# A static pass over pairs of experts in the second expert layer, followed by a loop of 128-token units, with the routing reordered

**Trace summary.** How to read it: one execution, slowest core, us unless ns; L and a number is a source line. 1 busy time by engine, 2 the same in 40 slices (tenths; PEclk the granted TensorE clock), 3 DMA queues, 4 the chain that set the end, 5 groups by cost and what they waited for, 6 DMA issues and landing times.

```text
span 1066.4 us, 15030 instructions
## 1 busy us (share of the span) xinstructions
PE 894.1 (84%) x4351; PEld 604.9 (57%) x4364; DVE 456.0 (43%) x921; ACT 325.7 (31%) x803; POOL 304.1 (29%) x406
## 2 busy tenths in 40 slices
PE   3699998998996889679999898459999999999930
PEld 2233335776762448338777687237676776676620
DVE  3767777135559113823585233931111111111127
ACT  2567765045232210130353401112222222222223
POOL 1400000000213444500000001234555555555437
PEclk9699998999988796689999999568999999999975
DMA  9200000000064587300001003045878888887742
GB/s 281 105 1 0 1 1 1 0 2 0 2 246 188 184 296 216 132 4 36 2 1 40 1 1 102 2 170 190 291 267 290 278 280 281 286 278 271 246 175 82
DMA packets 56807, 139.41 MB, mean 131 GB/s; under 512 B 13289, under 2 KB 14137, under 8 KB 56769
## 3 DMA queue, kind: packets, MB, share of 16 engines
q1 hardware_dynamic: 45632, 126.29, 33.3%
q0 software_dynamic: 11136, 12.62, 5.0%
HBM read 129.68 MB, written 24.38 MB: 144 GB/s over the span
## 4 chain that ended last, share of the span: by engine, by line
PE 56%; DVE 13%; issue 11%; DMA 7%; POOL 7%; ACT 3%; POOLq 1%; SPq 1%; DVEq 1%; ACTq 0%
PE PS L810 13%; PE PS L1125 4%; PE PS L840 4%; PE PS L779 4%; PE PS L1142 4%; DMA XN<-tok_scratch,icur 3%; PE PS L1158 3%; POOL chosen_scratch L484 3%; PE PS L903 3%; PE PS L1007 2%; PE PS L892 2%; PE PS L893 2%; POOL XN L474 2%; DVE B L1369 2%; PE PS L922 2%
## 5 line engine op out<-in xcount | busy, mean ns | idle before, releaser
L1125 PEld LDWEIGHTS PS<-XN,later 128*128 128x128 f32 x1152 | 148.6, 200 | 41.4 <-issue 22.7
L1560 DVE COPY B<-PS 80x512 f32<-80x512 f32 x72 | 49.5, 687 | 264.5 <-PE PS L1142 264.5
L1125 PE MATMUL PS<-XN,later 128*128 128x80 f32 x1152 | 148.0, 283 | 2.6 <-ACT XN L711 1.6
L417 POOL TENSOR_TENSOR X<-X,BC 128x512 f32<-128x512 f32 x32 | 44.0, 1394 | 352.4 <-DMA BC<-in_L_ffn_beta_dram 202.7
L1142 PE MATMUL PS<-later,XN 128*80 128x512 f32 x288 | 136.0, 595 | 0.0
L719 ACT ACTIVATE XN<-PS,cols_sm 128x80 f32<-128x80 f32 x144 | 39.2, 323 | 238.6 <-PE PS L1125 238.6
L779 PE MATMUL PS<-ident,XN 80*128 80x80 f32 (+1 forms) x400 | 68.1, 298 | 34.2 <-DMA XN<-tok_scratch,icur 17.1
L484 POOL DMA_INDIRECT chosen_scratch<-B,iout x72 | 68.2, 947 | 82.4 <-POOL iout L480 39.7
L474 POOL DMA_INDIRECT XN<-tok_scratch,icur x72 | 71.0, 986 | 66.1 <-POOL icur L471 60.8
L1369 DVE TENSOR_SCALAR B<-iota_h,edge_c 128x1024 bf16<-128x1024 f16 x156 | 67.8, 484 | 34.5 <-PE PS L893 27.0
L779 PEld LDWEIGHTS PS<-ident,XN 80*128 80x128 f32 (+1 forms) x400 | 57.8, 206 | 43.2 <-issue 34.4
(11 more groups left out here) (305 smaller groups left out, 1607.8 us busy)
## 6 DMA issues: line engine op xcount, KB each, us to landing
later<-in_L_ffn_W_dram SPq DMA_DIRECT2D x144, 512.0 KB, 4.6
later<-in_L_ffn_w_dram SPq DMA_DIRECT2D x20, 512.0 KB, 8.4
W<-in_L_ffn_w_dram SPq DMA_DIRECT2D x12, 512.0 KB, 10.5
CT<-chosen_scratch SPq DMA_DIRECT2D x8, 512.0 KB, 8.0
W<-in_L_mix_w_qkv_dram SPq DMA_DIRECT2D x3, 1024.0 KB, 11.7
X<-in_x_dram SPq DMA_DIRECT2D x4, 512.0 KB, 5.5
acc_scratch<-zero_f SPq DMA_DIRECT2D x1, 2048.0 KB, 10.1
tok_scratch<-XN SPq DMA_DIRECT2D x1, 2048.0 KB, 8.4
```

What stands on the lines that cost most here:

```text
L417: pool.tensor_tensor(X[:, m, :], X[:, m, :], BC[:, row, :], ALU.add).then_inc(S(f"x_biased{n}"), 1)
L1125: ins = pe.matmul(PS[:, 2 + b, j * n:(j + 1) * n], EW1[u][:, k, j:HID:HJ], gt[b][:, k, :], start=(k == 0), stop=(k == K - 1), skip_group_c ...
L1560: dve.tensor_copy(Y1[u], PS[0:C, 4 + u % 2, :]).then_inc(S("ey_done1"), 1)
```

**Timings so far.**

| what | value |
|---|---|
| median of 3 runs | 1070.69 us (1068.79 to 1074.11) |
| the profiled execution: its own time, its span | 1068.85 us, 1066.4 us |
| busy over the span: PE, DVE, ACT, POOL | 84%, 43%, 31%, 29% |
| evictions of a unit's result (line 1560, one per unit) | x72 |
| 760 to 860 us, inside the loop: PE busy, granted clock, DMA share, rate | 97.79 of 100 us, 1.00, 0.83, 280 GB/s |
| 1000 to 1066 us: PE busy, DMA share | 22.02 of 66 us, 0.42 |

**Computes.**

```python
def _L1_ffn_ref(x, Wg, bg, W1, b1, W2, b2, gamma, beta):   # x [1024, 512]
    probs = jax.nn.softmax(x @ Wg + bg, axis=-1)           # 64 experts
    topk_vals, topk_idx = jax.lax.top_k(probs, 2)
    sparse_w = jnp.sum(jax.nn.one_hot(topk_idx, E) * topk_vals[..., None], axis=-2)
    h = jax.nn.relu(jnp.einsum('bsd,edh->bseh', x, W1) + b1)      # W1 [64, 512, 256]
    expert_out = jnp.einsum('bseh,ehd->bsed', h, W2) + b2         # W2 [64, 256, 512]
    out = jnp.einsum('bse,bsed->bsd', sparse_w, expert_out) + x
    mu = out.mean(-1, keepdims=True); var = ((out - mu) ** 2).mean(-1, keepdims=True)
    return (out - mu) * jax.lax.rsqrt(var + 1e-5) * gamma + beta
```

**Modification.**

- The second expert layer gets a static pass of 32 steps. Step p takes the experts 2p and 2p+1, at most 64 tokens of each, as two halves of 128 rows. The tokens are stationary and the weights moving, as in the first layer: W1 gives 128x256, VectorE copies it, TensorE transposes it, W2 gives 128x512.
- The weights of the static pass are loaded in the order of the experts into eight buffers; the first four loads follow the last mixing stage, the next four the store of the normalised tokens.
- What an expert has beyond 64 tokens goes, in units of up to 128 tokens, through the old loop. It runs at least three turns of four units.
- The choice of experts is made on the logits and no longer on the probabilities; the exponentials run beside it. The row tables are made with fewer, larger VectorE instructions.
- The eight matmuls of the b2 share and their addition move behind the loop. The addition of beta moves into the static pass.

```diff
-C = 80
-NC = -(-N // C)
+PAIRS1 = E1 // 2
+C = 128
+NC = -(-(N - CAP) // C)
 U = 4
 R0 = 7
-MAXT = E1 + (2 * N - E1) // C + U
-MAXT -= MAXT % U
+R1 = 8
+MAXO = 32
+MAXT = PAIRS1 + MAXO
...
+            def load_first(e):
+                u = e % R1
+                sp.dma_start(EWf1[u], A["L1_ffn_W1"][e].rearrange("(p k) n -> p (k n)", p=P)
+                             ).then_inc(S(f"ew{u}_in1"), 16)
+                sp.dma_start(EWf2[u], A["L1_ffn_W2"][e].rearrange("(p k) n -> p (k n)", p=P)
+                             ).then_inc(S(f"ew{u}_in1"), 16)
+
             sp.wait_ge(*count("mix_ready1", T))
-            sp.dma_start(B2R1, A["L1_ffn_b2"]).then_inc(S("late_in"), 16)
-
+            for e in range(U):
+                load_first(e)
             sp.dma_start(BC[:, 0, :], A["L1_ffn_gamma"].partition_broadcast(P)).then_inc(S("late_in"), 16)
             sp.dma_start(BC[:, 1, :], A["L1_ffn_beta"].partition_broadcast(P)).then_inc(S("late_in"), 16)
 
 
             sp.wait_ge(*count("xn_ready3", T))
             sp.dma_start(toks[1].rearrange("(t p) d -> p t d", p=P), H[:, :, :]).then_inc(S("tok_out"), 16)
+            for e in range(U, R1):
+                load_first(e)
+            sp.wait_ge(*count("logit_ready1", 1))
+            sp.dma_start(B2R1, A["L1_ffn_b2"]).then_inc(S("late_in"), 16)
+            for e in range(R1, E1):
+                sp.wait_ge(*count("ey_ready1", (e - R1) // 2 + 1))
+                load_first(e)
+
             sp.wait_ge(*count("table_ready", 3))
-            turns = sp.value_load(trow_i[0:1, P:P + 1], min_val=3, max_val=MAXT // U)
-
-            def load1(i, u):
+            turns = sp.value_load(trow_i[0:1, P:P + 1], min_val=3, max_val=MAXO // U)
+
+            def load_rest(i, u):
                 e = sp.value_load(trow_i[0:1, ds(U * i + u, 1)], min_val=0, max_val=E1 - 1)
                 sp.dma_start(EWf1[u], A["L1_ffn_W1"][ds(e, 1)].rearrange("a (p k) n -> p (a k n)", p=P)
-                             ).then_inc(S(f"ew{u}_in1"), 16)
+                             ).then_inc(S(f"ew{u}_in2"), 16)
                 sp.dma_start(EWf2[u], A["L1_ffn_W2"][ds(e, 1)].rearrange("a (p k) n -> p (a k n)", p=P)
-                             ).then_inc(S(f"ew{u}_in1"), 16)
-
-            sp.wait_ge(*count("mix_ready1", T))
+                             ).then_inc(S(f"ew{u}_in2"), 16)
+
...
+            def gather_first(p):
+                if p >= U:
+                    pool.wait_ge(*count(f"g{p % U}_in1", 16 * (p // U)))
+                    pool.wait_ge(*count("eT_ready1", p + 1 - U))
+                pool.indirect_dma_start(G1[p % U], None, toks[1],
+                                        bass.IndirectOffsetOnAxis(ap=rows_i[:, 0, p:p + 1], axis=0),
+                                        bounds_check=N - 1, oob_is_err=False).then_inc(S(f"g{p % U}_in1"), 16)
+
+            def scatter_first(p):
+                if p >= U:
+                    pool.wait_ge(*count(f"y{p % U}_out1", 16 * (p // U)))
+                pool.wait_ge(*count("ey_done1", p + 1))
+                pool.indirect_dma_start(chosen_d, bass.IndirectOffsetOnAxis(ap=rows_i[:, 1, p:p + 1], axis=0), Y1[p % U],
+                                        None, bounds_check=2 * N - 1, oob_is_err=False).then_inc(S(f"y{p % U}_out1"), 16)
 
...
+            pool.wait_ge(*count("rows_ready", 2))
+            pool.wait_ge(*count("tok_out", 32))
+            for p in range(U):
+                gather_first(p)
+            pool.wait_ge(*count("late_in", 48))
+            for p in range(U, PAIRS1):
+                gather_first(p)
+                scatter_first(p - U)
+                if p % 3 == 1 and p // 3 - 1 < T:
+                    last_bias(p // 3 - 1)
             pool.wait_ge(*count("table_ready", 3))
-            pool.wait_ge(*count("tok_out", 32))
-            turns = pool.value_load(trow_i[0:1, P:P + 1], min_val=3, max_val=MAXT // U)
+            turns = pool.value_load(trow_i[0:1, P:P + 1], min_val=3, max_val=MAXO // U)
...
+            def rows_T1(p):
+                pe.wait_ge(*count(f"g{p % U}_in1", 16 * (p // U + 1)))
+                if p >= 2:
+                    pe.wait_ge(*count("eT_done1", p - 1))
+                for k in range(K):
+                    ins = tr(p % 2, k * P, G1[p % U][:, k:D:K])
+                ins.then_inc(S("eT_ready1"), 1)
+
+            def hidden1(p):
+                us = (2 * p % R1, (2 * p + 1) % R1)
+                pe.wait_ge(*count("eT_done1", p + 1))
+                if p >= 2:
+                    pe.wait_ge(*count("hid_done1", p - 1))
+                for u in us:
+                    pe.wait_ge(*count(f"ew{u}_in1", 32 * (2 * p // R1 + 1)))
+                for k in range(K):
+                    for b, u in enumerate(us):
+                        ins = pe.matmul(PS[b * CAP:(b + 1) * CAP, 2 + p % 2, 0:HID], GT1[p % 2][:, k, b * CAP:(b + 1) * CAP],
+                                        EW1[u][:, k, :], start=(k == 0), stop=(k == K - 1))
+                ins.then_inc(S("eh_ready1"), 1)
+
+            def hidden_T1(p):
+                pe.wait_ge(*count("hid_done1", p + 1))
+                if p >= 2:
+                    pe.wait_ge(*count("eh_done1", p - 1))
+                for j in range(HJ):
+                    ins = tr(6 + p % 2, j * P, HA1[p % 2][:, j:HID:HJ])
+                ins.then_inc(S("hidT_ready1"), 1)
+
+            def rows_out1(p):
+                us = (2 * p % R1, (2 * p + 1) % R1)
+                if p >= 2:
+                    pe.wait_ge(*count("ey_done1", p - 1))
+                pe.wait_ge(*count("eh_done1", p + 1))
+                for j in range(HJ):
+                    for b, u in enumerate(us):
+                        ins = pe.matmul(PS[b * CAP:(b + 1) * CAP, 4 + p % 2, :], HT1[p % 2][:, j, b * CAP:(b + 1) * CAP],
+                                        EW2[u][:, j, :], start=(j == 0), stop=(j == HJ - 1))
+                ins.then_inc(S("ey_ready1"), 1)
+
...
+            pe.wait_ge(*count("rows_ready", 2))
             pe.wait_ge(*count("swT_done", 2))
-            pe.wait_ge(*count("late_in", 48))
-            for m in range(T):
-                if m >= 4:
-                    pe.wait_ge(*count("rb_done1", m - 3))
-                pe.matmul(PS[:, 4 + m % 4, :], SWT[:, m * P:(m + 1) * P], B2R1[:, :], start=True, stop=True
-                          ).then_inc(S("rb_ready1"), 1)
-
-            pe.wait_ge(*count("hot_ready", 1))
-            for a in range(2 * T):
-                ins = pe.matmul(PS[0:C, 0, 0:MAXT], lane_hot[:, a, :], tile_hot[:, a, :], start=(a == 0),
-                                stop=(a == 2 * T - 1))
-            ins.then_inc(S("rows_summed"), 1)
             pe.wait_ge(*count("table_ready", 3))
-            pe.wait_ge(*count("rows_ready", 1))
-            pe.wait_ge(*count("rb_done1", T))
-            turns = pe.value_load(trow_i[0:1, P:P + 1], min_val=3, max_val=MAXT // U)
-            experts_begin(1)
+            for p in range(2):
+                rows_T1(p)
+            hidden1(0)
+            hidden_T1(0)
+            for p in range(PAIRS1):
+                if p + 2 < PAIRS1:
+                    rows_T1(p + 2)
+                else:
+                    expert_T(p + 2 - PAIRS1, p + 2 - PAIRS1, 0)
+                if p + 1 < PAIRS1:
+                    hidden1(p + 1)
+                else:
+                    expert_h(0, 0, 0)
+                rows_out1(p)
+                if p + 1 < PAIRS1:
+                    hidden_T1(p + 1)
+            turns = pe.value_load(trow_i[0:1, P:P + 1], min_val=3, max_val=MAXO // U)
             for u in range(U):
-                expert(1, 0, u, first=True)
+                expert(0, u)
             with pe.Fori(1, turns - 1) as i:
                 for u in range(U):
-                    expert(1, i, u)
+                    expert(i, u)
             for u in range(U):
-                expert(1, turns - 1, u, last=True)
+                expert(turns - 1, u, last=True)
+
+            pe.wait_ge(*count("late_in", 48))
+            for m in range(T):
+                if m == 6:
+                    pe.wait_ge(*count("ey_done2", U * turns))
+                pe.matmul(PS[:, (6 + m) % 8, :], SWT[:, m * P:(m + 1) * P], B2R1[:, :], start=True, stop=True
+                          ).then_inc(S("rb_ready1"), 1)
...
+            def keep_hidden1(p):
+                dve.wait_ge(*count("eh_ready1", p + 1))
+                if p >= 2:
+                    dve.wait_ge(*count("hidT_ready1", p - 1))
+                dve.tensor_copy(HA1[p % 2], PS[:, 2 + p % 2, 0:HID]).then_inc(S("hid_done1"), 1)
+
+            def pair_out(p):
+                dve.wait_ge(*count("ey_ready1", p + 1))
+                if p >= U:
+                    dve.wait_ge(*count(f"y{p % U}_out1", 16 * (p // U)))
+                dve.tensor_copy(Y1[p % U], PS[:, 4 + p % 2, :]).then_inc(S("ey_done1"), 1)
+
+            def expert_out(i, u):
                 e = U * i + u
-                dve.wait_ge(*count(f"ey_ready{L}", e + 1))
```

(159 more changed lines are left out.)

223 lines of the change are left out of this document (97 added, 126 removed).

**After the run.** The edit saved 7.8% of the run time.

The changed kernel takes 986.23 us (median of 5 runs, 979.27 to 988.68), the kernel before in the same comparison 1068.79 us. The ratio is 0.9224, 95% interval 0.9194 to 0.9255. The profiled execution took 979.27 us, with a span of 977.4 us; it is the quickest of the five. Of the 89.0 us between the two spans 6.8 lie ahead of everything that the change touches: the issue of the last weights of the attention stands at 559.03 us before and at 552.20 after.

A forecast was written before the change was run, and what follows sets the result against it. It took the TensorE-bound loop to become a DMA-bound pass: first pair near 708 us, 28 pairs 188, last pair about 5, 12 units 55, tail 45, span 1002; predicted 1004 us, 980 to 1030 in 8 of 10 cases.

The forecast's parts named there:

- TensorE-bound loop becomes a DMA-bound pass: Second expert layer: loop bound by TensorE, 4.27 us a unit, becomes a pass bound by weight loads, 6.7 us a pair.
- Cost of a pair on TensorE: Static pass: a pair of experts costs TensorE 0.92 + 1.88 + 1.87 = 4.7 us, as in the first layer.
- Cadence of the pass: Static pass: 5.9 us for 2.1 MB of weights plus 0.8 for gathers and scatters, 6.7 a pair, 188 for 28 pairs.
- Start of the pass: Routing: b2 matmuls, 14.0 us, leave the path, small VectorE steps are added; first transposes near 697 us, 17 earlier.
- The early weight loads: Start of the static pass: eight experts are loaded early, the first pair ends near 708 us, then 28 pairs follow.
- The loop for the rest: Loop after the static pass: the minimum of 12 units at 4.6 us each, 55 us, ending near 957 us.
- The tail: After the expert loop: 45 us as before, from 1021.4 to 1066.4; moved b2 matmuls hide behind last scatter and reload.
- The way to the other side: Static pass: waiting for weights drops TensorE to half clock, 9.4 us a pair, time about 1130 us; slower given 0.04.

**Why the prediction was right, with a pass that was quicker than forecast.**

**The cause of the outcome.** The kernel became 82.6 us quicker (1068.79 to 986.23) because the expert layer's work moved from one unit of at most 80 tokens at a time, on the whole of TensorE, to two experts at a time, each on one half of it. Of the 89.0 us between the two traces the expert work gives 72.7 and the shorter routing 15.1, the stage behind the experts became 5.6 longer, and the remaining 6.9 are not the work of the change. The old loop was bound by TensorE: with 280 GB/s cut to 166 by leaving out most of W2, its time stayed (ratio 0.9974, interval 0.9944 to 1.0004). The new pass needs 4.5 us of TensorE for two experts where two units took 8.0 (1.84 + 0.46 + 1.72 = 4.02 each). With both experts of a pair on the same half it needed 7.95 us, and the time was 1056.8 us in one run, where the kernel before took 1065.92: without the two halves running at the same time all but 9 us of the gain is gone. This depends on where the output rows lie, not strictly on the order: with the two halves issued in turn instead of alternating a pair took 5.4 us of TensorE and the time hardly changed (987.71 us, ratio 0.9277 instead of 0.9224). The Trainium skill, "TensorE: Matmul & The Clock Gate", Part 3: Packing small matmuls — row/col tiling, says that outputs at different PSUM partitions put narrow matmuls on different column groups, which run concurrently; the traces agree, 1.88 us against 3.60 for the same 16 instructions.

**TensorE-bound loop becomes a DMA-bound pass: right.** The forecast was that weights, 2.1 MB a pair, would set the pace. From 735 to 860 us the DMA share is 1.02, the rate 396 GB/s, and TensorE is busy for 98.48 of 125 us. With most of W2 left out a pair fell from 5.8 to 4.7 us and the time to 948.67 us in one run. By then TensorE is the limit again, busy for 102.27 of 105 us.

**Cost of a pair on TensorE: right.** The forecast took 4.7 us from the first expert layer's pairs; measured 4.5. The same form in another stage was the best row to price it by.

**Cadence of the pass: mis-sized, the largest miss.** The forecast let 28 pairs of weights follow the first result at 6.7 us each, 188 us, and put the last result 5 us behind the last load. Measured, the last load lands at 870.57 us, 169.2 behind the first result at 701.36: 6.0 us a pair. In the stretch where the DMA engines are full a pair takes 5.8 (24 results from 740.88 to 880.36 us). The forecast scaled the old loop's weight queue to full use: 15.07 MB / (0.712 x 60 us) = 353 GB/s, 5.9 us for 2.1 MB. But the share of a queue that is not full did not scale: in the full stretch loads of the same size moved 43.42 MB in 92.7% of 120 us, 390 GB/s, 5.4 us. Gathers and scatters took 9.1%, 0.5 us a pair, not 0.8. The first layer of the kernel before had the number, in its DMA queues from 375 to 388 us:

```profile
q1 hardware_dynamic: 1183, 4.33, 84.3%
q0 software_dynamic: 262, 0.44, 19.4%
```

Its weight queue moves 4.33 MB in 84.3% of 13 us, 395 GB/s. The forecast read only the total of that stretch, 367 GB/s, in which the GpSimd queue with its scatters took 19.4%, and called it agreement. The Trainium skill, "Perfetto Trace Analysis", Roofline, says that a core can pull more than its 358 GB/s share of the memory when it alone of its pair is active, up to about 435; the 396 GB/s here agree.

**Two smaller errors of the pass went the other way, by luck.** The engines were not full at once (share 0.62 from 700 to 708 us); with this, and with what else holds up the first loads, which no run here separates, it came to 6.0 us a pair and not 5.8. And the last result came 9.8 us behind the last load, not 5: it waits for the W1 block of its own pair, the W2 block of the pair before, and the transposes and the W1 block of the first loop unit. With 5.8 us a pair the forecast's own sum gives 28 x 5.8 + 5 = 167 us from the first result to the last; measured 179.0, forecast 193.

**Start of the pass: right, on terms that do not add up to it.** Forecast: the first transposes 17 us earlier, at 697 us. They come at 692.0, but 6.9 us of that were gained ahead of the routing, in work that the change does not touch, by a difference between executions. The routing itself became 15.1 us shorter. The forecast had one term for its 17, the 14.0 us of the b2 matmuls, and some small added steps; it gave no source for the other 3. On the chain 14.0 went with these matmuls and 3.4 behind the row tables, where a copy of indices on GpSimd (4.08 us) is no longer waited for; 1.0 went ahead of them; and the row-table matmuls cost 3.3 more (7.10 us at a granted clock of 0.50, 3.85 before at 0.73). With the b2 matmuls put back in front the kernel took 994.95 us, ratio 0.9332 instead of 0.9224: about 11 us. The first result, forecast for 708 us, came at 701.4, early by about the 6.9 us of this execution.

**The early weight loads: worth less than their traffic.** With the first eight experts' weights loaded only after the row table the kernel took 992.88 us, 7 to 10 us more, not the 21 us that 8.4 MB take at full rate. The eight buffers are full until the first pair ends, so with early loads the DMA engines are little used at the start of the pass (share 0.11 from 692 to 700 us), and the late loads fill just this stretch.

**The loop for the rest: right in number, a little dear.** The minimum of 12 units ran, as forecast. They took 48.2 us (880.36 to 928.54), forecast 55, or 4.6 each: a unit of 128 rows cost as little as one of 80 had, since 16 W1 instructions with 128 columns take 1.88 us, hardly above the 1.84 with 80.

**The tail: a term missing, and a point misread.** The b2 matmuls and additions do hide behind the reload, as forecast: the additions end at 936.3 us and the first reloaded rows are added at 938.2. The forecast kept the old tail, 45 us from 1021.4 us on. But at 1021.4 us only the 71st of 72 results is ready; the last is copied from 1023.16 on, so the old loop took 309.2 us and the old tail 43.2. The new tail takes 48.9, which is 5.6 more. The waits of SyncE at the end:

```profile
SPq L49 <- PEq L49: 6.4, 1, 6.4
SPq L49 <- DMA out_dram<-X: 2.5, 1, 2.5
```

After the last store SyncE waits 6.4 us for the sequencer of TensorE at the end of the block; before, this was 0.2 us. These 6.2 us are all of the growth: from the last result to the issue of the last store it is 39.4 us now and 40.0 before. Five variants of the changed kernel show 6.4 as well, among them the one with the b2 matmuls in front, so these are not the cause. What TensorE's sequencer does there was not tried and stays open.

**The way to the other side did not come.** It was a fall to half clock while TensorE waits for weights. Between 740 and 860 us, in about 21 pairs, TensorE waited 17 times for weights, 1.9 us at most, and the granted clock from 735 to 860 us was 0.99. A small piece of it came once: from 732 to 735 us TensorE was busy for 1.49 of 3 us, the granted clock was 0.74 and then 0.69 until 741, and one pair took 2.77 + 2.58 us for W1 and W2 where the others take 1.95 + 1.73. The full clock in the first layer's dense stretch, read before, had spoken against it.

So the time, forecast at 1004 us within 980 to 1030, came out at 986.2. Against the forecast span of 1002 us the traced one of 977.4 is 6.6 us earlier at the first result, which is chance of this execution, 14 shorter in the pass, 8 shorter in the loop, and 4 longer behind it, counted from the forecast's 45.

**What to carry to other kernels.**

When work on few rows is bound by TensorE, put two independent problems on the two halves of the output rows and keep the rows stationary; then ask at once what the next limit is, here the weights, and price it from a stretch in which that resource is already full. The share of a queue at part load is a poor base for its full rate. A load moved forward can be worth much less than its traffic, here 7 to 10 us of 21, where the engines would stand idle at its old place too, and a short computation moved behind other waits was worth most of what it cost on the path, here 11 of 14 us.

**What the runs showed of the hardware that was not expected.**

- The weight queue's rate for each unit of its share was higher where the DMA engines were full, all with loads of 512 KB: 353 GB/s at a share of 0.71 in the old loop and 362 at 0.73 in the pass with both experts on one half (31.59 MB in 72.7% of 120 us), against 395 at 0.84 in the first layer and 390 at 0.93 in the new pass. The cause stays open.
- 48 more moving columns were almost free: 16 instructions of W1 take 1.84 us with 80 columns and 1.88 with 128.
- With the halves issued in turn, W2 instructions of one half started before W1 instructions of the other that stand ahead of them in the program. The timeline of TensorE in that run (start, length of the group, line, count):

```profile
801.00 2.20 PE L1203 MATMUL PS<-W,XN 128*64 128x256 f32 x13
802.83 0.64 PE L1222 MATMUL PS<-later,XN 128*64 128x512 f32 x1
803.04 0.59 PE L1203 MATMUL PS<-W,XN 128*64 128x256 f32 x2
803.31 0.59 PE L1222 MATMUL PS<-later,XN 128*64 128x512 f32 x1
803.47 0.38 PE L1203 MATMUL PS<-W,XN 128*64 128x256 f32 x1
803.69 1.88 PE L1222 MATMUL PS<-later,XN 128*64 128x512 f32 x6
```

  All 16 W1 instructions stand ahead of the eight of W2 in the program, and three of them start after the first W2. The ends of matmuls are modelled in this profile, so the reading rests on the starts. It fits the 5.4 us that a pair cost in this order.
- The end of the block: 6.4 us of SyncE waiting for TensorE's sequencer after the last store, against 0.2 us in the kernel before.
